# Row statistics in two stretches, and other forms for three small VectorE steps, in a fused convolution and spectral kernel

### What does this kernel compute?

```python
x = x + conv_per_sample(_gn(x), agg_w)          # agg_w: 4 kernels mixed by softmax attention
v = _gn(x)                                       # statistics of the first layer's result
alpha = fft2(v)
C = einsum('biox,oikp->bikpx', alpha, A)         # A, Bm = 1 / (i omega - pole)
D = einsum('bikpx,xikq->bikpq', C, Bm)
output_residue2 = einsum('bikpq,ikpq->bkpq', D, weights_residue)   # the pole sums
x1 = ifft2(einsum('biox,oxik->bkox', alpha, S)).real
x = x + x1 + x2 / Nx / Ny                        # x2 from output_residue2 and exp(pole * t)
```

### What does the change do?

Row statistics are taken over two stretches of rows, 0 to 149 and 150 to 255, rather than after each group: the first in two parts after the evictions of groups 5 and 6, the second after the last group. The first `wave_x` product may start its first half before the last group is evicted. The weights' rounding to half precision is a `max` of two operands instead of a copy, the mean correction adds a broadcast operand instead of a scalar, and the pole sums are added up by element-wise additions instead of strided reductions.

```diff
--- before.py
+++ after.py
@@ -478,6 +478,8 @@
 NGR = len(GROUPS)
 LAG_Y, LAG_E, LAG_M = 4, 6, 7
 SUM_AT = 2
+STAT_ROWS = (0, GROUPS[4][1] * RO, H)
+NSTAT = len(STAT_ROWS) - 1
 
 
 def spectral_order():
@@ -541,14 +543,14 @@
         ws = [ctx.enter_context(nc.sbuf_tensor(f"ws{r}", [P, 3, NO], F16)) for r in range(2)]
         Eb = sb("Eb", [P, 2, 2, 2, P])
         prod = sb("prod", [P, 2, 4, P])
-        part = sb("part", [P, 4, 2 * P])
+        part = sb("part", [P, 2, 4, P])
         F = sb("F", [P, 2 * P])
         Gs, Gx, rr = sb("Gs", [P, P]), sb("Gx", [P, P]), sb("rr", [P, P])
 
-        st = sb("st", [P, NG, 2, NGR, 6])
-
-        _n = NG * 2 * 2 * NGR
-        cm, sq = (part[:].rearrange("p a b -> p (a b)")[:, r * _n:(r + 1) * _n].rearrange("p (g h q) -> p g h q", g=NG, h=2) for r in range(2))
+        st = sb("st", [P, NG, 2, NSTAT, 6])
+
+        _n = NG * 2 * 2 * NSTAT
+        cm, sq = (part[:].rearrange("p a b c -> p (a b c)")[:, r * _n:(r + 1) * _n].rearrange("p (g h q) -> p g h q", g=NG, h=2) for r in range(2))
         s1, s2, mvx = sb("s1", [P, NG, 2]), sb("s2", [P, NG, 2]), sb("mvx", [P, 2, NG])
         sm = sb("sm", [P, 8, NG])
         r2 = sb("r2", [P, NG])
@@ -671,7 +673,7 @@
 
                 lk(dve.scalar_tensor_tensor(out=wb[:, 1], in0=cst(const, "centre"), scalar=cur[:, KE:KE + 1], in1=wb[:, 1],
                                             op0=ALU.mult, op1=ALU.add))
-                lk(dve.tensor_copy(ws[0][:], wb[:]))
+                lk(dve.tensor_tensor(ws[0][:], wb[:], wb[:], ALU.max))
                 dve.tensor_tensor(ws[1][:], wb[:], ws[0][:], ALU.subtract).then_inc(weights, 1)
 
             def body(n, s, last):
@@ -699,7 +701,14 @@
 
                     dve.wait_ge(z_sum, NG * n + g + 1)
                     z0 = Z[:, 0, 2 * g:2 * g + 2, 0]
-                    dve.tensor_scalar(z0, z0, sm[:, 4, g:g + 1], None, ALU.add).then_inc(z_fixed, 1)
+                    dve.tensor_tensor(z0, z0, sm[:, 4, g:g + 1].broadcast_to([P, 2]), ALU.add).then_inc(z_fixed, 1)
+
+                def rows_stats(Y, part, groups):
+
+                    for g in groups:
+                        for h in range(2):
+                            ins = dve.bn_stats(st[:, g, h, part], Y[:, h, 2 * g:2 * g + 2, STAT_ROWS[part]:STAT_ROWS[part + 1]])
+                    return ins
 
                 for q, (j0, j1) in enumerate(GROUPS):
                     rows = min(RO * j1, H) - RO * j0
@@ -713,16 +722,16 @@
                                                 psV[:, slot, 0, 0:rows * C].rearrange("p (y o) -> p y o", o=C),
                                                 halves[:, slot, 0:rows * C].rearrange("p (y o) -> p y o", o=C), op)
                     ins.then_inc(v_emptied, 1)
-                    dve.wait_ge(v_emptied, PAIRS * n + 2 + q + 1)
-                    for h in range(2):
-                        for g in range(NG):
-                            ins = dve.bn_stats(st[:, g, h, q], Y[:, h, 2 * g:2 * g + 2, RO * j0:RO * j0 + rows])
+                    if q in (5, 6):
+                        dve.wait_ge(v_emptied, PAIRS * n + 2 + 5)
+                        rows_stats(Y, 0, range(4 * (q - 5), 4 * (q - 4)))
                     if q == NGR // 2:
 
                         dve.wait_ge(r_done, n + 1)
                         dve.wait_ge(rr_stored, 16 * n + 16)
                         dve.tensor_scalar(rr[:], psS[:, P:2 * P], 0.5 / (PIX * H_SCALE), None, ALU.mult).then_inc(rr_ok, 1)
-                lk(ins)
+                dve.wait_ge(v_emptied, PAIRS * n + 2 + NGR)
+                lk(rows_stats(Y, 1, range(NG)))
                 sv = st[:].rearrange("p g h q (e v) -> p (g h) (q e) v", e=2)
                 cmv, sqv = (t.rearrange("p g h q -> p (g h) q") for t in (cm, sq))
                 lk(dve.tensor_tensor(cmv, sv[:, :, :, 0], sv[:, :, :, 1], ALU.mult))
@@ -771,12 +780,15 @@
                     mm = psM[:].rearrange("p (i c n) -> p i c n", i=4, c=2)
                     for comp in range(2):
                         wv = Wm[:, comp, 4 * q:4 * q + 4].rearrange("p i (o n) -> p i o n", o=1).broadcast_to([P, 4, 2, 64])
-                        ins = dve.tensor_tensor(prod[:, comp].rearrange("p i (c n) -> p i c n", c=2), mm, wv, ALU.mult)
+                        to = prod if q else part
+                        ins = dve.tensor_tensor(to[:, comp].rearrange("p i (c n) -> p i c n", c=2), mm, wv, ALU.mult)
                         if comp:
                             ins.then_inc(m_used, 1)
                     dve.wait_ge(m_used, 4 * n + q + 2)
-                    lk(dve.tensor_reduce(part[:, q].rearrange("p (a n) -> p a n", a=2), prod[:].rearrange("p a i n -> p a n i"), AX.X, ALU.add))
-                lk(dve.tensor_reduce(F[:], part[:].rearrange("p q n -> p n q"), AX.X, ALU.add))
+                    if q:
+                        lk(dve.tensor_tensor(part[:], part[:], prod[:], ALU.add))
+                lk(dve.tensor_tensor(prod[:, :, 0:2], part[:, :, 0:2], part[:, :, 2:4], ALU.add))
+                lk(dve.tensor_tensor(F[:].rearrange("p (a n) -> p a n", a=2), prod[:, :, 0], prod[:, :, 1], ALU.add))
                 Fr0, Fr1, Fi0, Fi1 = (F[:, 64 * k:64 * k + 64] for k in range(4))
                 dve.tensor_tensor(Gs[:, 0:64], Fr0, Fi1, ALU.subtract)
                 dve.tensor_tensor(Gx[:, 64:], Fr0, Fi1, ALU.subtract)
@@ -849,10 +861,10 @@
                 for kind, g, h in ORDER:
                     if kind == "wave_x":
                         q = NGR + g
-                        if g == 0:
-                            pe.wait_ge(v_emptied, PAIRS * n + 2 + NGR)
                         pe.wait_ge(v_emptied, PAIRS * n + q + 1)
                         for yh in range(2):
+                            if g == 0 and yh:
+                                pe.wait_ge(v_emptied, PAIRS * n + 2 + NGR)
                             for i in range(2):
                                 for half in range(2):
                                     a = 256 * i + P * half
```

### Where does the old version spend its time?

One profiled execution on the slowest core, in us unless ns is written; L12 is line 12 of the kernel. 1 busy time (PEld: TensorE's weight loads), 2 busy tenths in 40 slices (PEclk: granted clock), 3 DMA queues, 4 the chain that ended last, 5 costly groups with the idle time before them and its releaser, 6 DMA issues. The chain is left out here.

```text
span 7488.6 us, 207232 instructions
## 1 busy us (share of the span) xinstructions
PE 5883.5 (79%) x84432; PEld 5147.5 (69%) x84432; DVE 5563.6 (74%) x12554; ACT 3418.1 (46%) x4761; POOL 1728.9 (23%) x675
## 2 busy tenths in 40 slices
PE   0018888888888888898914878778778599999999
PEld 0017777777777777787814666667667488888888
DVE  8956777777777777777799999999989555555555
ACT  0015444544444444554304767767767233333333
POOL 4712211212211222222103444444444000000000
PEclk9989999999999999999957999999999799999999
DMA  8745555555555555555302434334343466556664
GB/s 355 314 99 98 93 105 102 103 99 98 83 105 102 107 97 105 98 92 98 77 24 103 160 138 160 152 145 160 143 154 140 117 174 174 165 166 175 175 170 141
DMA packets 925195, 1004.85 MB, mean 134 GB/s; under 512 B 65070, under 2 KB 903342, under 8 KB 903470
## 3 DMA queue, kind: packets, MB, share of 16 engines
q1 hardware_dynamic: 924334, 992.40, 50.1%
HBM read 587.44 MB, written 404.82 MB: 133 GB/s over the span
## 5 line engine op out<-in xcount | busy, mean ns | idle before, releaser
L844 PE MATMUL psV<-ws,X 128*128 128x96 f16 x24768 | 1108.2, 209 | 233.5 <-issue 119.6
L844 PEld LDWEIGHTS psV<-ws,X 128*128 128x128 f16 x24768 | 1097.9, 100 | 242.6 <-issue 124.4
L803 POOL TENSOR_TENSOR X<-raw_x,X 128x2048 f16<-128x2048 f32 x192 | 683.6, 3561 | 2512.0 <-ACT raw_x L922 2512.0
L1470 PEld LDWEIGHTS psX<-HL,SB 128*128 128x128 f16 x24384 | 795.3, 100 | 364.9 <-issue 336.3
L1470 PE MATMUL psX<-HL,SB 128*128 128x64 f16 x24384 | 820.9, 196 | 248.8 <-DVE SB L1290 206.9
L934 ACT ACTIVATE halves<-psV 128x480 f32<-128x480 f32 (+2 forms) x544 | 312.6, 575 | 1296.2 <-PE psV L844 839.7
L1404 POOL TENSOR_TENSOR D<-D,stdp 128x1024 f32<-128x1024 f32 x256 | 493.5, 1928 | 979.4 <-DVE SB L1290 979.4
L859 PE MATMUL psV<-const,U 128*128 128x128 f32 x4096 | 555.6, 299 | 142.8 <-DVE U L712 118.6
L859 PEld LDWEIGHTS psV<-const,U 128*128 128x128 f32 x4096 | 539.0, 213 | 182.8 <-DVE U L712 123.2
L1681 PEld LDWEIGHTS psB<-inv,Zr 128*128 128x128 f32 x4096 | 618.2, 191 | 52.6
L1622 DVE SCALAR_TENSOR_TENSOR O<-psB,bt,hb 128x256 f32<-128x256 f32 x512 | 247.6, 484 | 514.2 <-ACT hb L1649 514.2
(11 more groups left out here) (278 smaller groups left out, 9923.8 us busy)
## 6 DMA issues: line engine op xcount, KB each, us to landing
raw_x<-in_x SPq DMA_DIRECT2D x1248, 128.0 KB, 5.1
x_in<-in_x SPq DMA_DIRECT2D x32, 4096.0 KB, 12.5
coef<-U SPq DMA_DIRECT2D x128, 1024.0 KB, 8.9
D<-coef SPq DMA_DIRECT2D x64, 2048.0 KB, 12.9
coef<-D SPq DMA_DIRECT2D x64, 2048.0 KB, 7.7
G<-coef SPq DMA_DIRECT2D x128, 1024.0 KB, 10.7
out<-O SPq DMA_DIRECT2D x128, 1024.0 KB, 4.5
raw_x<-in_x SPq DMA_DIRECT2D x160, 48.0 KB, 1.9
```

The lines of the kernel that those rows point to most:

```text
L803: pool.tensor_tensor(Xs[1][:, j0:j1, 1:W + 1], raw_x[:, c % 2, 0:j1 - j0], Xs[0][:, j0:j1, 1:W + 1], ALU.subtract).then_inc(normed, 1)
L844: mm = pe.matmul(out[:, (j - j0) * NO:(j - j0 + 1) * NO], Xs[xr][:, j, h * P + dx:h * P + dx + P], ws[wr][:, dx], start=(t + dx == 0), sto ...
L1470: mm = pe.matmul(acc[:, :, b], S[:, p, 2 * (HEADS * (f % 2) + b) + q], column(moving[r][q], b), start=(q + t == 0), stop=(q + t == 3))
```

### How fast was the old version?

| | before |
|---|---|
| time, median of 3 runs | 7503.22 us |
| the profiled execution's own time | 7490.51 us |
| its span | 7488.6 us |
| TensorE matmul busy | 5883.5 us (79%) |
| VectorE busy | 5563.6 us (74%) |
| ScalarE busy | 3418.1 us (46%) |
| GpSimd busy | 1728.9 us (23%) |
| row statistics (L719), VectorE | 577.2 us, 4608 calls |
| mean granted TensorE clock | 0.941 |

### Faster or slower?

The edit hardly moved the run time (+0.24%).

The kernel after takes 7521.69 us (median of 19 runs, 7504.35 to 7538.63), the kernel before 7502.45 us (19 runs, 7486.28 to 7516.72): a ratio of 1.0024, 95% interval 1.0015 to 1.0034. It is slower by about 19 us, though VectorE has 450 us less to do. The profiled execution of after is longer than that of before by 37 us, more than the medians are apart, so its parts are read sample by sample and not as one sum.

A forecast was written before the change was run, and what follows sets the result against it. In the wave stage, about 101 us a sample, TensorE and VectorE were taken to set the pace in turns. The terms -24 - 5 + 8 gave about -20 us, so 7484 us, range 7450 to 7548.

The forecast's parts named there:

- Most of the statistics are hidden beside TensorE's row products: Row convolutions: TensorE sets the pace, so most of the statistics removed there (nine calls of 16 become two) were hidden.
- The lengths of the new calls: Row statistics: 3.1 us in each of groups 5 and 6 instead of 2.06, then about 4.6 us instead of 1.59.
- The hand-over at the end of the rows: From rows to spectral products: longer second stretch against VectorE's 1.94 us wait and smaller operations, 0 to +0.3 us a sample.
- The strongest way to the other side: Third product: TensorE idles about 3.6 us before it, half speed follows, some 2 us a sample, for 7540 us.
- A gain of 24 us at the turn of a pair of samples: Where TensorE stands 6.28 us: pole sums by additions save 1.5 us, 16 times, some 24 us.
- The further -5 us of the prediction's sum: A term of -5 in the sum -24 - 5 + 8; the prediction names no place for it.
- Gains and costs add up: Whole kernel: the separate terms were summed, -24 - 5 + 8, to about -20 us.
- The rounding falls from 4.07 to 0.4 us and brings nothing: Weights' rounding: 4.07 us falls to about 0.4 us, but the weights are wanted some 20 us later, so no gain.

### Why was the prediction wrong?

The main cause of the measured outcome is the statistics part of the change, which alone made the kernel 35 us slower (7538.79 us, ratio 1.0051, 1.0034 to 1.0069), while the new forms alone made it 40 us faster (7463.91 us, 0.9941, 0.9927 to 0.9956). What costs is the block of 16 calls (4.6 us in place of 1.6) behind the last eviction of the rows from PSUM. It stands on VectorE ahead of the eviction of the first product along x, which the third product waits for, as the two share a PSUM slot. With TensorE's idle time filled by products that nobody reads, the block cut to 1.6 us (rows 150 to 239 left out) brought that eviction 3.0 us forward (9.44 to 6.43 us after the last row product), the scale of the sample 1.44 us, and the kernel from 7384.53 to 7339.81 us.

- *Most of the statistics are hidden beside TensorE's row products.* Right: VectorE's busy time fell from 5563.6 to 5113.5 us, and the kernel got slower.
- *The lengths of the new calls, 3.1 us for a part of the first stretch and 4.6 us for the second.* Right: 3.04 and 4.59 us. That the last eviction of the rows would end about where it did was off to the good side: it ended 0.8 us earlier (2.74 in place of 3.58 us after the last row product).
- *The hand-over at the end of the rows costs 0 to 0.3 us a sample, some 8 us in the sum, since VectorE waited there for a product anyway.* This step failed: the scale, on which ScalarE's part of the products along y hangs, came 0.93 us later a sample (19.78 against 18.85 us after the last row product), 30 us in 32 samples. Up to the eviction of the first product the step holds: that ends at 9.41 us, against 9.17 us before. But the prediction stopped there. VectorE's wait had been TensorE's slow clock. With TensorE's idle time filled, so that it kept its full clock, the first eviction of the kernel before ended at 8.05 us, and of the kernel after at 9.44 us, still behind its statistics. So the change filled one loss (1.12 us) with a longer one of its own (1.39 us), and the idle time it left ahead of the third product brought the slow clock back, 1.05 us at the third eviction (14.55 against 13.50 us with the idle time filled). At full clock in both, the scale still came 0.76 us later (18.49 against 17.73 us): that is the block's, and the clock adds 0.17 us.
- *The strongest way to the other side: half clock at the third product, some 2 us a sample, 7540 us.* Half clock at the third product is what the trace of the kernel after shows, in 21 of 30 samples, with about 1 us a sample in the mean at the third eviction. It was ranked behind the gain, and should not have been: the idle time reckoned there, 3.6 us, was nearly the 3.72 us that had been followed by half clock before. But it set nothing against the new loss for the slow clock that the kernel before had paid at its first product (1.12 us up to the scale, against 1.29 us after). That the measured 7521.69 us lies between 7484 and 7540 us is therefore luck: net, the clock adds 0.17 us a sample where 2 us were reckoned.
- *A gain of 24 us at the turn of a pair of samples (the end of the loop's body), where TensorE starts just after VectorE's last sums.* This step failed too. The pole sums did bring a gain, and alone a larger one, 48 us (7461.63 us beside 7510.04 us, ratio 0.9936, 0.9921 to 0.9952), but not where it was said. VectorE ended 1.4 us earlier at the turn and TensorE stood 6.29 us as before (6.28): the end of the one and the start of the other only lay side by side. The Trainium skill, "Runtime: NRT & Kernel Launch", section "Instruction fetch mechanics", says that a taken branch out of the loaded window has to fetch instructions before it goes on; the idle time with no releaser at the loop's end agrees with that, and no run here takes the branch away. With the pole sums alone, the gain showed in the rows of the samples that follow without a turn (36.35 to 34.65 us): a wait of 0.28 us for VectorE was gone, and TensorE's gaps without a releaser were shorter. That the one made the other is not shown: with TensorE's idle time filled in the kernel before, the wait was still there and these rows lasted 34.39 us. The further -5 us of the prediction's sum are told of no row; that wait in every second sample comes to 4.5 us.
- *Gains and costs add up.* They did not: 35 us more and 40 us less leave about 19 us more. In the kernel after, the rows of those samples last 36.49 us again, and TensorE's waits without a releaser are 127.1 us in the wave stage, against 101.4 us with the pole sums alone and 119.6 us before. What makes them grow with the statistics part stays open, so what the statistics alone cost beyond the way to the scale (0.89 us a sample, 28 of the 35 us) is not explained either.
- *The rounding falls from 4.07 to 0.4 us and brings nothing.* Right in the sum: it fell to 0.46 us, and the subtraction behind it rose from 0.46 to 4.08 us. The rounding had started 0.08 us ahead of GpSimd's operation, the subtraction 0.41 us behind its start. A second operand did not take VectorE out of GpSimd's way: the Trainium skill, "SBUF — State Buffer", section "Who interferes with whom", says that a VectorE instruction with two inputs in SBUF contends with a GpSimd instruction that reads it. The trace agrees for the subtraction, which ends 0.3 us behind GpSimd's operation.

### What carries over to other kernels?

Ask of work that is hidden beside another engine where it will stand when it is gathered into fewer calls: it is cheaper in sum, but here a block behind the last eviction was on the way, and its length there (4.6 us in place of 1.6) counted, not the 450 us of VectorE's time saved. Where VectorE waits for a product, find out whether the product is late because TensorE came out of idle time at half clock; such a wait is no free room, since filling TensorE's gap took it away here (8.05 us in place of 9.17 us for the first eviction), and moving the gap moved the slow clock to a later product. Two events that lie side by side at a loop's end are tied only if one moves with the other.

### What did the runs show that was not expected?

- Products that nobody reads, in the idle time ahead of the first and third product, made both kernels faster, the kernel before by 155 us (7348.47 against 7503.76 us, ratio 0.9794) and the kernel after to 7384.53 us (0.9841). In the stage that was changed 64 and 53 us of it are seen; about 80 us more came off a later stage with the same instructions (1797.8 to 1714.9 us, and 1792.9 to 1715.4 us). There TensorE's gaps without a releaser stood at other places, about the same in sum, and VectorE's waits for its products, some 90 us, were gone; why the gaps moved these runs do not show. So a total can move by 1% through a stage that no edit touched, and a change is better judged by the stretch that it touches.
- The gaps of TensorE without a releaser in the rows, 0.6 to 3.3 us long before, are not fixed to the code of the rows: in the samples that follow without a turn TensorE idled 2.07 us there before, 0.74 us with the pole sums alone and 0.50 us with the idle time ahead of the first product filled. What sets them is open.
